# A scan kernel's last stage: three of image 0's six z tiles are made by TensorE at the end of the scan, and their silus come first on ScalarE

## The chip, the cores and the metric

One core of one Trainium2 chip. The metric is the device time of one execution in microseconds. The times in this document are medians of several runs; the profile is of one execution.

## What is computed

Two layers are applied one after the other to an image batch x of 4 x 32 x 32 pixels with 192 channels (384 inside a layer). All arithmetic is float32.

```
# layer 0 (xn = group norm of x)
x_val, z = xn @ W_in split in two                 # 384 channels each
u  = silu(depthwise 3x3 conv of x_val + conv_b)
y  = sum of four selective scans of u (rows, columns, both directions)
y  = layer_norm(y) * gamma + beta
x  = x + (y * silu(z)) @ W_out
# layer 1 (xn = group norm of the new x)
p  = depthwise 3x3 conv of (xn @ W_in1 + b_in1)
m  = p + 0.25 * (exponential averages of p: right, left, down, up)
x  = x + layer_norm(m) @ W_out1 + b_out1
```

The part that the change touches is silu(z) of layer 0 for the first half of image 0.

## The kernel before

The data lie channel-major: 384 inner channels are three tiles of 128 partitions (tile c), 192 model channels are two tiles of 96. A half image is 512 pixels, which is what one PSUM bank holds of a tile. The engines run hand-written instruction lists, one per engine, tied by semaphores; each list is executed in its order, so a waiting instruction holds up all that stands behind it on its engine.

There are three stages, each a block with a barrier at its end at which all engines must arrive (line 426 in the profile):

- *Load, normalise and convolve* (`load_normalise_and_convolve`). It leaves the convolved tiles in `u` and the normalised image 0 in `t.xz`.
- *The scan* (`selective_scans`). Its rows are run in a loop whose length depends on the data: each engine runs `head(c)` for row c, then waits for flags that VectorE writes (`judge`, lines 877 and 880), loads them into a register and so learns whether there is another row. In this execution three rows are run, and the long part `rest` for one of them only. A row ends on VectorE with four additions into `y` (line 853). TensorE's last work in a row is the score matmul (line 766); after it, it only waits for the flags. The scan's sums `ps_y` lie in PSUM banks 0 to 2.
- *The last stage* (`gate_mix_and_project`). Layer norm of layer 0, the gate, the projection and all of layer 1. Its parts are numbered by half images: n = 0 to 7 are the eight half images of layer 0, 8 to 15 those of layer 1.

The start of the last stage, which the change touches:

- VectorE first sets up constants (`mark_segments` and `mixing_kernels`, lines 1864 to 1801) and then runs `centre(0)` to `centre(3)`, which subtract the mean of each pixel (lines 1746 and 1748), `scale(0, 0)` and `scale(0, 1)` (line 1756) and `apply_gate(0, 0)` (line 1764).
- TensorE makes the means by a matmul with a matrix of equal weights: `mean(0)` and `mean(1)` (line 1478, six matmul records each), `mean(2)` and `mean(3)` (line 1484; each waits until the centre before it is done, and `mean(2)` for `centre(1)`), and the variances (line 1493 for n = 0 and 1, line 1497 for 2 and 3). Between them stand the z tiles (`z`, line 1506): z(j, half, c) multiplies `t.xz` by the weights, two matmuls (four records) into one of two ring banks. A z tile may be made only when the silu of the one two places before it has been read (`ring_read`). `shift_of_beta` (line 1585) waits for `centre(3)`. `project_gate` (line 1515) multiplies the gated half image by W_out.
- ScalarE squares the centred tiles (`squares`, lines 1190 and 1194), takes the reciprocal standard deviation as exp(-0.5 ln(var)) (`reciprocal_std`, lines 1204 and 1206) and the silus (`silu_z`, line 1261). Silu, and ln with exp, need different tables, and `load_tables` (line 1183) stands wherever the list goes from one to the other. `scale_output_weights` (line 1211) waits for `shift_of_beta`.
- GpSimd adds the three tiles for the means and the squares (lines 1133 to 1143).
- SyncE loads x again (line 1114).

A table `RING` lists the order in which tiles pass through the two ring banks; item p goes to bank p modulo 2.

Of the kernel before, what the change touches and what calls it, by code (L numbers as in the profile page):

```python
# [25 lines left out]
P = 128  # L26
# [12 lines left out]
LATE = 5  # L39
SETUP = 6  # L40
# [378 lines left out]
def selective_scans(nc, t, sems, u, y):  # L419
# [6 lines left out]
    with ExitStack() as ctx:  # L426
# [91 lines left out]
        def rows(eng, head, rest, within=False):  # L518
# [206 lines left out]
        def _(pe):  # L725
# [43 lines left out]
            def rest(c, part):  # L769
# [233 lines left out]
def gate_mix_and_project(nc, t, sems, d, out, y, u):  # L1003
# [16 lines left out]
    RING = ("z000 z001 z002 z010 z011 z012 z100 z101 z102 z110 z111 z112 l000 l001 l020 l021 l010 l011 z200 z201 z202 "  # L1020
            "z210 z211 z212 z300 z301 z302 z310 l100 l101 l120 l121 z311 z312 l110 l111 l200 l201 l220 l221 l210 l211 "
            "p2200 p2201 p2210 p2211 l300 l301 l320 l321 p2000 l310 l311 p2001 p2010 p2011 p3200 p3201 p3210 p3211 p3000 "
            "p3001 p3010 p3011 p3100 p3101 p3110 p3111").split()
# [6 lines left out]
    with ExitStack() as ctx:  # L1030
        sem = lambda what: ctx.enter_context(nc.semaphore(f"t_{what}"))
        sb = lambda what, shape: ctx.enter_context(nc.sbuf_tensor(f"t_{what}", shape, F32))
        psum = lambda what, shape: ctx.enter_context(nc.psum_tensor(f"t_{what}", shape, F32))
# [20 lines left out]
        ring = psum("ring", [P, 2, NX])  # L1054
        conv_ps = psum("conv_ps", [P, 2, ROWS, WW])
# [8 lines left out]
            sem("scaled"), sem("gated"), sem("projected"), sem("weighed"), sem("out_read"))  # L1064
        xz_ready, xn_ready, ring_ready, ring_read = sem("xz_ready"), sem("xn_ready"), sem("ring_ready"), sem("ring_read")
# [5 lines left out]
        ema_steps = [[sem(f"ema_{axis}_steps{i}") for i in range(LAST)] for axis in "wh"]  # L1071
# [26 lines left out]
        def mean_place(n):  # L1098
            return conv_bank[n % 2] if at_end(n) else mean_ps[:, :]

        def var_place(n):
            return ring[:, n % 2, :] if n >= END else out_banks[:, n, :] if n < 2 else var_ps[:, :]
# [78 lines left out]
        def _(act):  # L1181
# [138 lines left out]
            load_tables(SILU)  # L1320
            squares(0)
            squares(1)
            silu_z(0, 0, 0)
# [4 lines left out]
            load_tables(SILU)  # L1328
            silu_z(0, 0, 1, 2)
# [727 lines left out]
```

## Time and profile before

| what | value |
|---|---|
| median of 3 runs | 627.09 us (626.51 to 627.61) |
| the profiled execution, its time | 626.66 us |
| its span, first to last instruction | 624.8 us |
| TensorE busy | 530.1 us (85%) |
| VectorE busy | 521.5 us (83%) |
| ScalarE busy | 339.7 us (54%) |
| GpSimd busy | 156.3 us (25%) |
| mean granted TensorE clock | 0.859 of full |
| scan ends, last stage begins | 279.2 us |

### The profile page before, as it was taken

The numbers are of one execution on the slowest core, as the hardware profiler recorded it, in microseconds if no ns is written. First come the engines' busy times: TensorE is split into PE (matmuls) and PEld (weight loads), VectorE is DVE, ScalarE is ACT, GpSimd is POOL, SyncE is SP. The second block draws the span as 40 slices with busy tenths as digits, with TensorE's granted clock in tenths as the row PEclk, the third lists the DMA queues.
The fourth block names the chain that finished last, engine by engine and source line by source line (L and its number), as shares of the span: only waits on it lengthen the run. The fifth ranks groups of instructions, "written<-read, shape, count | busy, mean of one in ns | idle before, by whom it ended". The sixth has DMA issues, their size and how long they took to land.

```text
span 624.8 us, 5048 instructions
## 1 busy us (share of the span) xinstructions
PE 530.1 (85%) x1452; PEld 263.0 (42%) x1452; DVE 521.5 (83%) x527; ACT 339.7 (54%) x509; POOL 156.3 (25%) x126
## 2 busy tenths in 40 slices
PE   7999999567479974628997998899999889778995
PEld 6444444133247751303442443344444544546542
DVE  2999999799787769995657999899899999999443
ACT  3446544467866617675869745734571843732440
POOL 5000000102576702035606220000620033215200
PEclk7999999756575555658999997999999899998999
DMA  9200000000000000007000000000000000010102
GB/s 245 68 1 0 1 1 0 0 0 2 1 1 0 0 4 0 0 8 195 0 1 0 1 0 1 0 1 0 2 0 0 1 1 0 1 50 11 40 16 86
DMA packets 3748, 11.50 MB, mean 18 GB/s; under 512 B 412, under 2 KB 808, under 8 KB 3720
## 3 DMA queue, kind: packets, MB, share of 16 engines
q1 hardware_dynamic: 2960, 9.87, 5.9%
q10 hardware_dynamic: 760, 1.30, 0.8%
q8 instruction: 13, 0.21, 0.1%
q14 instruction: 15, 0.12, 0.1%
HBM read 8.02 MB, written 3.15 MB: 18 GB/s over the span
## 4 chain that ended last, share of the span: by engine, by line
PE 25%; DVE 23%; issue 4%; ACT 2%; DVEq 0%; ACTq 0%
DVE y L1780 11%; PE t_out_ps L1515 8%; PE t_ring L1506 6%; PE t_conv_ps L1575 2%; DVE t_ema_h L1786 2%; PE t_conv_ps L1478 2%; DVE t_ema_w L1786 2%; PE t_ring L1564 2%; PE t_conv_ps L1615 1%; DVE y L1748 1%; DVE y L1756 1%; DVE y L1764 1%; PE t_mean_ps L1484 1%; DVE u L1861 1%; PE t_conv_ps L1536 1%
## 5 line engine op out<-in xcount | busy, mean ns | idle before, releaser
L1780 DVE SCALAR_TENSOR_TENSOR y<-t_pad,inner_params,y 128x1024 f32<-128x1024 f32 x64 | 92.6, 1452 | 1.6
L280 DVE SCALAR_TENSOR_TENSOR u<-c_pad,inner_params,u 128x1024 f32<-128x1024 f32 x64 | 82.2, 1284 | 2.2
L1515 PE MATMUL t_out_ps<-y,inner_params 128*96 128x512 f32 x180 | 80.0, 594 | 2.9 <-DVE y L1764 1.8
L1575 PE MATMUL t_conv_ps<-t_pad,t_diag 128*128 128x512 f32 x144 | 62.6, 592 | 0.0
L1133 POOL TENSOR_TENSOR t_sum_y<-y 128x512 f32<-128x512 f32 x12 | 21.3, 1774 | 164.4 <-DVE y L1844 141.3
L197 PE MATMUL banks<-c_ten_pad,c_diag 128*128 128x512 f32 x128 | 55.9, 593 | 0.0
L1506 PE MATMUL t_ring<-xz,model_params 96*128 96x512 f32 x96 | 47.0, 634 | 4.4 <-ACT t_gate L1261 4.4
L1515 PEld LDWEIGHTS t_out_ps<-y,inner_params 128*96 128x96 f32 x180 | 28.9, 163 | 48.7 <-issue 46.2
L1564 PE MATMUL t_ring<-t_xn,model_params 96*128 96x512 f32 x96 | 43.6, 598 | 2.1 <-ACT t_pad L1271 2.0
L575 POOL TENSOR_TENSOR ssm_drive<-ssm_drive,ssm_dtu 128x528 f32<-128x528 f32 (+1 forms) x15 | 38.4, 2563 | 25.8 <-DVE ssm_drive L938 25.8
L186 PE MATMUL banks<-xn,model_params 96*128 96x512 f32 x96 | 43.2, 607 | 0.0
L779 PE MATMUL banks<-ssm_hc,inner_params 128*128 128x176 f32 (+1 forms) x90 | 34.7, 554 | 9.4 <-DVE ssm_hc L952 9.4
L752 PE MATMUL banks<-ssm_xd,ssm_half_ident 44*128 44x176 f32 (+2 forms) x36 | 19.4, 638 | 26.7 <-ACT ssm_xd L607 16.6
L1575 PEld LDWEIGHTS t_conv_ps<-t_pad,t_diag 128*128 128x128 f32 x144 | 27.2, 189 | 34.7 <-issue 34.7
L197 PEld LDWEIGHTS banks<-c_ten_pad,c_diag 128*128 128x128 f32 x128 | 24.0, 189 | 29.8 <-issue 29.8
L1141 POOL TENSOR_TENSOR t_sum_square<-t_square 128x512 f32<-128x512 f32 x12 | 18.1, 1506 | 72.3 <-PE t_var_ps L1497 37.8
L1748 DVE TENSOR_TENSOR y<-y,t_mean_ps 128x1536 f32<-128x1536 f32 x12 | 21.0, 1749 | 14.5 <-PE t_mean_ps L1484 14.5
L779 PEld LDWEIGHTS banks<-ssm_hc,inner_params 128*128 128x128 f32 x90 | 24.2, 309 | 18.0 <-DVE ssm_hc L952 12.3
L1506 PEld LDWEIGHTS t_ring<-xz,model_params 96*128 96x128 f32 x96 | 18.9, 201 | 28.4 <-issue 28.4
L584 POOL TENSOR_SCALAR y<-u,inner_params 128x1024 f32<-128x1024 f32 x3 | 3.3, 1117 | 106.7 <-SPq L426 106.7
L1615 PE MATMUL t_conv_ps<-t_kernels,t_gate 128*128 128x128 f32 x160 | 22.8, 303 | 6.9 <-DVE y L1850 5.5
L186 PEld LDWEIGHTS banks<-xn,model_params 96*128 96x128 f32 x96 | 18.8, 197 | 23.3 <-issue 23.3
(193 smaller groups left out, 1036.2 us busy)
## 6 DMA issues: line engine op xcount, KB each, us to landing
u<-in_x SPq DMA_DIRECT2D x4, 768.0 KB, 10.1
xn<-in_x SPq DMA_DIRECT2D x3, 768.0 KB, 15.4
out<-u SPq DMA_DIRECT2D x3, 768.0 KB, 4.3
inner_params<-in_inner_params SPq DMA_DIRECT2D x1, 769.0 KB, 9.1
out<-u SPq DMA_DIRECT2D x2, 384.0 KB, 3.0
model_params<-in_model_params ACTq DMA_DIRECT2D x2, 288.0 KB, 8.4
xn<-in_x ACTq DMA_DIRECT2D x1, 384.0 KB, 5.6
xn<-in_x SPq DMA_DIRECT2D x1, 384.0 KB, 4.9
```

Source lines behind the costliest of these rows:

```text
L186: last = pe.matmul(ring[:, place, :], t.w_in0[:, k, c * P:(c + 1) * P], x[:, k, b, cols(half)], start=(k == 0), stop=(k == MT - 1))
L197: last = pe.matmul(conv_ps[:, half, :, :], diag[:, k, :], padded(b, TEN)[:, half * ROWS + i:(half + 1) * ROWS + i, j:j + WW], start=(k == ...
L280: dve.scalar_tensor_tensor(out, window, t.conv_w0[:, c, k:k + 1], out, ALU.mult, ALU.add).then_inc(taps_done[c], 1)
L575: pool.tensor_tensor(here, here, dtu[:, :, :, lo:hi], ALU.mult).then_inc(driven[1], 1)
L779: last = pe.matmul(ps_y[:, k, :, lo:hi], t.ident, hc(hi - lo)[:, k, :, :], start=first, stop=closes, skip_group_check=True)
L1506: last = pe.matmul(ring[:, item % 2, :], t.w_in0[:, k, DI + c * P:DI + (c + 1) * P], xz[:, k, cols(half)], start=(k == 0), stop=(k == MT - 1))
L1515: last = pe.matmul(place[:, m, :], w[:, k, m * MP:(m + 1) * MP], part(b, half, k), start=(k == 0), stop=(k == CT - 1))
L1564: last = pe.matmul(ring[:, item % 2, :], t.w_in1[:, k, c * P:(c + 1) * P], xn[:, k, cols(half)], start=(k == 0), stop=(k == MT - 1))
L1575: last = pe.matmul(conv_ps[:, half, :, :], diag[:, k, :], pad[TEN][:, half * ROWS + di:(half + 1) * ROWS + di, dj:dj + WW], start=(k == 0) ...
L1615: last = pe.matmul(conv_bank[q // 4][:, (q % 4) * P:(q % 4 + 1) * P], by_pixel[:, axis, q, :], kernels[:, axis, :], start=True, stop=True)
L1748: dve.tensor_tensor(lines(b, half), lines(b, half), mean_ps[:, None, :].broadcast_to([P, CT, NX]), ALU.subtract).then_inc(centred, CT)
L1780: dve.scalar_tensor_tensor(here, window, t.conv_w1[:, c, k:k + 1], here, ALU.mult, ALU.add).then_inc(taps_done[c], 1)
```

## The change

It does four things.

1. When TensorE has left the loop over the scan's rows, it waits until the sums' banks and the loop's other readers are done, and multiplies image 0's first three z tiles (half 0, tiles 0 to 2) into PSUM banks 0, 1 and 2. For this the loop also counts its rows and its additions in registers. This is still ahead of the barrier.
2. The last stage takes its banks as parts of the same PSUM tensor, in the same places: banks 0, 1 and 2 are its `mean_ps`, `var_ps` and the first of `out_ps`. TensorE waits there by a new semaphore `early_read` before it first writes to each of them.
3. ScalarE's list of the last stage begins with the three silus. The two places at which they stood are empty, and one `load_tables(SILU)` moves from ahead of `scale_output_weights` to behind `squares(3)`.
4. TensorE's list of the last stage no longer has `z(0, 0, 0)` and `z(0, 0, 1, 2)`; the three names leave `RING`.

A bookkeeping of semaphores in `ema_forward` is written more generally (its counts stay the same), and a call is indented so that the PSUM tensor lives on; both are left out below.

```diff
+EARLY = ((0, 1, 2),)
...
@@ selective_scans, rows @@
                     else:
                         head(c)
                         load()
+                    eng.reg_alu(done, done, 1, ALU.add)
             eng.nop()
+            return eng.snap(done)
@@ selective_scans, TensorE @@
                 add_up(last_job)
-
+                pe.reg_alu(rests_added, rests_added, NDIR, ALU.add)
+
+            rests_added = pe.alloc_register("rests_added")
+            pe.reg_mov(rests_added, 1)
             pe.sem_inc(xdbl_ready, 1)
             project_dt(0)
             pe.wait_ge(setup, CT + SETUP)
-            rows(pe, head, rest)
+            total, rests = rows(pe, head, rest), pe.snap(rests_added)
+            pe.wait_ge(pre_copied, CT * total + CT)
+            pe.wait_ge(xd_copied, 2 * total + 2)
+            pe.wait_ge(weighed[0], CT * total)
+            pe.wait_ge(rest_added, rests)
+            for half in range(len(EARLY)):
+                for c in range(CT):
+                    for k in range(MT):
+                        pe.matmul(t.banks[:, EARLY[half][c], :], t.w_in0[:, k, DI + c * P:DI + (c + 1) * P],
+                                  t.xz[:, k, half * NX:(half + 1) * NX], start=(k == 0), stop=(k == MT - 1))
@@ gate_mix_and_project @@
-    RING = ("z000 z001 z002 z010 z011 z012 z100 z101 z102 z110 z111 z112 l000 l001 l020 l021 l010 l011 z200 z201 z202 "
+    RING = ("z010 z011 z012 z100 z101 z102 z110 z111 z112 l000 l001 l020 l021 l010 l011 z200 z201 z202 z210 z211 z212 "
...
-        mean_ps, var_ps = psum("mean_ps", [P, NX]), psum("var_ps", [P, NX])
-        out_banks = psum("out_ps", [P, MT, NX])
+        mean_ps, var_ps, out_banks, ring = t.banks[:, 0, :], t.banks[:, 1, :], t.banks[:, 2:4, :], t.banks[:, 4:6, :]
...
@@ ScalarE @@
             def silu_z(j, half, *tiles):
                 for c in tiles:
+                    if j == 0 and half == 0:
+                        act.activation(gate[:, half, c, :], t.banks[:, EARLY[half][c], :], ACT.Silu).then_inc(early_read, 1)
+                        continue
...
             load_tables(SILU)
+            silu_z(0, 0, 0, 1, 2)
             squares(0)
             squares(1)
-            silu_z(0, 0, 0)
             squares(2)
             load_tables(EXP_AND_LN)
             reciprocal_std(0)
             reciprocal_std(1)
-            load_tables(SILU)
-            silu_z(0, 0, 1, 2)
             scale_output_weights()
             squares(3)
+            load_tables(SILU)
             silu_z(0, 1, 0, 1)
@@ TensorE, mean and variance @@
+                    if n == 2:
+                        pe.wait_ge(early_read, 1)
...
+                    if n == 0:
+                        pe.wait_ge(early_read, n + 3)
...
+                    if n == 2:
+                        pe.wait_ge(early_read, 2)
@@ TensorE, shift_of_beta and the list @@
+                pe.wait_ge(early_read, 1)
...
             mean(2)
-            z(0, 0, 0)
             variance(0)
             variance(1)
             mean(3)
-            z(0, 0, 1, 2)
             shift_of_beta()
@@ VectorE, apply_gate @@
-                    dve.wait_ge(ring_read, z_at(j, half, k) + 1)
+                    if j == 0 and half == 0:
+                        dve.wait_ge(early_read, CT * half + k + 1)
+                    else:
+                        dve.wait_ge(ring_read, z_at(j, half, k) + 1)
```

TensorE's list from the end of the scan's last loop to the first variances of the last stage. Before (L766 is the score matmul, L1478 mean(0) and mean(1), L1506 z, L1493 variance(0) and variance(1), L1585 shift_of_beta):

```order
L766 MATMUL banks<-inner_params,ssm_score 1x128 x2
L527 TENSOR_LOAD ssm_flags [waits ssm_flags_ready]
...
L1478 MATMUL t_conv_ps<-y,avg_inner 128x512 x6
L1484 MATMUL t_mean_ps<-t_sum_y,avg_inner 128x512 [waits t_centred,t_sum_y_done]
L1506 MATMUL t_ring<-xz,model_params 128x512 x2
L1493 MATMUL t_out_ps<-t_ema_w,avg_inner 128x512 [waits t_squared] x6
L1484 MATMUL t_mean_ps<-t_sum_y,avg_inner 128x512 [waits t_centred,t_sum_y_done]
L1506 MATMUL t_ring<-xz,model_params 128x512 x2
L1506 MATMUL t_ring<-xz,model_params 128x512 [waits t_ring_read]
L1506 MATMUL t_ring<-xz,model_params 128x512
L1585 MATMUL t_mean_ps<-inner_params 96x1 [waits t_centred]
```

The same stretch with the change (L824 is the added matmul, L1493 mean(0) and mean(1), L1512 variance(0) and variance(1), L1607 shift_of_beta, L1527 z):

```order
L769 MATMUL banks<-inner_params,ssm_score 1x128 x2
L528 TENSOR_LOAD ssm_flags [waits ssm_flags_ready]
...
L824 MATMUL banks<-xz,model_params 128x512 [waits ssm_rest_added,ssm_weighed_first,ssm_xd_copied]
L824 MATMUL banks<-xz,model_params 128x512 x5
...
L1493 MATMUL banks<-y,avg_inner 128x512 x6
L1501 MATMUL banks<-t_sum_y,avg_inner 128x512 [waits t_early_read,t_centred,t_sum_y_done]
L1512 MATMUL banks<-t_ema_w,avg_inner 128x512 [waits t_squared,t_early_read]
L1512 MATMUL banks<-t_ema_w,avg_inner 128x512 [waits t_squared] x5
L1501 MATMUL banks<-t_sum_y,avg_inner 128x512 [waits t_centred,t_sum_y_done]
L1607 MATMUL banks<-inner_params 96x1 [waits t_centred,t_early_read]
```

Six matmuls moved from between the means to ahead of the barrier, and the variances and `shift_of_beta` now follow the means directly.

ScalarE's list at the start of the last stage, from its third table load in the kernel before (L1183 loads tables, L1261 is a silu, L1211 `scale_output_weights`, L1194 `squares(3)`, L1204 the ln of `reciprocal_std(2)`):

```order
L1183 ACT_TABLE_LOAD
L1261 ACTIVATE t_gate<-t_ring 128x512 [waits t_ring_ready] x2
L1211 ACTIVATE inner_params<-inner_params 128x192 [waits t_shift_product]
L1211 ACTIVATE inner_params<-inner_params 128x192 x2
L1194 ACTIVATE t_square<-y 128x1536 [waits t_sum_square_done,t_centred]
L1261 ACTIVATE t_gate<-t_ring 128x512 [waits t_ring_ready] x2
L1183 ACT_TABLE_LOAD
L1204 ACTIVATE t_rstd<-t_var_ps,gn_eps 128x512 [waits t_var_ready]
```

With the change:

```order
L1224 ACTIVATE inner_params<-inner_params 128x192 [waits t_shift_product]
L1224 ACTIVATE inner_params<-inner_params 128x192 x2
L1207 ACTIVATE t_square<-y 128x1536 [waits t_sum_square_done,t_centred]
L1196 ACT_TABLE_LOAD
L1277 ACTIVATE t_gate<-banks 128x512 [waits t_ring_ready] x2
L1196 ACT_TABLE_LOAD
L1217 ACTIVATE t_rstd<-banks,gn_eps 128x512 [waits t_var_ready]
```

The table load now stands behind the squares, directly ahead of the first silu of half 1.

## Rows read from the trace of the kernel before

**Rows 1.** Busy us (records) of PE, PEld, DVE, ACT, POOL by stretch; clock; DMA.

```profile
272.00:279.00 7.00, 0.00 (x0) 0.00 (x0) 6.63 (x10) 5.21 (x7) 0.00 (x0) 0.50 0.00 0
...
286.00:328.00 42.00, 39.93 (x105) 17.45 (x104) 22.57 (x29) 29.93 (x41) 15.77 (x18) 1.00 0.18 43
```

**Rows 2.** Timeline, VectorE, around the barrier (start, us, what, idle before and releaser).

```profile
276.52 2.35 DVE L853 TENSOR_TENSOR y<-ssm_gate,y 128x384 f32 x3
279.46 0.91 DVE L1864 MEMSET u<- 128x1024 f32 x1 [0.58 <-PEq L426]
...
284.77 1.87 DVE L1746 TENSOR_TENSOR y<-y,t_conv_ps 128x512 f32<-128x512 f32 x3
287.60 1.88 DVE L1746 TENSOR_TENSOR y<-y,t_conv_ps 128x512 f32<-128x512 f32 x3 [0.97 <-PE t_conv_ps L1478]
290.83 1.75 DVE L1748 TENSOR_TENSOR y<-y,t_mean_ps 128x1536 f32<-128x1536 f32 x1 [1.35 <-PE t_mean_ps L1484]
298.56 1.75 DVE L1748 TENSOR_TENSOR y<-y,t_mean_ps 128x1536 f32<-128x1536 f32 x1 [5.98 <-PE t_mean_ps L1484]
```

**Rows 3.** Timeline, TensorE matmuls, end of the scan and start of the last stage.

```profile
266.83 1.44 PE L766 MATMUL banks<-inner_params,ssm_score 128*1 128x128 f32 x6
279.21 8.35 PE L1478 MATMUL t_conv_ps<-y,avg_inner 128*128 128x512 f32 x12 [10.94 <-PEq L426]
289.63 1.10 PE L1484 MATMUL t_mean_ps<-t_sum_y,avg_inner 128*128 128x512 f32 x2 [2.07 <-DVE y L1746]
290.56 1.88 PE L1506 MATMUL t_ring<-xz,model_params 96*128 96x512 f32 x4
292.28 5.32 PE L1493 MATMUL t_out_ps<-t_ema_w,avg_inner 128*128 128x512 f32 x12
...
298.29 3.60 PE L1506 MATMUL t_ring<-xz,model_params 96*128 96x512 f32 x8
301.73 1.10 PE L1585 MATMUL t_mean_ps<-inner_params 128*96 128x1 f32 x12
...
307.07 1.88 PE L1506 MATMUL t_ring<-xz,model_params 96*128 96x512 f32 x4
...
326.82 1.02 PE L1484 MATMUL t_mean_ps<-t_sum_y,avg_inner 128*128 128x512 f32 x2
```

**Rows 4.** The barrier's own instructions: who arrives when (line 426, engine queues).

```profile
L426 PEldq DRAIN  x1: 13/13/13, 271.9 to 271.9; - x1
```

**Rows 5.** Two stretches in which TensorE starts at the half clock, and its clock after.

```profile
227.00:234.00 7.00, 6.58 (x24) 4.50 (x25) 4.59 (x8) 0.72 (x1) 0.00 (x0) 0.50 0.02 5
234.00:235.00 1.00, 1.00 (x5) 0.52 (x4) 1.00 (x2) 0.71 (x2) 0.00 (x0) 1.00 0.00 0
...
279.00:285.00 6.00, 5.79 (x7) 2.53 (x8) 5.24 (x7) 1.28 (x1) 5.64 (x5) 0.50 0.82 188
285.00:286.00 1.00, 1.00 (x3) 0.38 (x2) 1.00 (x3) 0.53 (x1) 1.00 (x4) 0.91 1.04 254
```

**Rows 6.** Timeline, ScalarE, first squares of the last stage, and from its third table load.

```profile
285.47 1.82 ACT L1190 ACTIVATE t_ema_w<-y 128x512 f32<-128x512 f32 x3 [4.71 <-DVE y L1746]
...
299.00 1.28 ACT L1183 ACT_TABLE_LOAD   x1
300.30 0.60 ACT L1261 ACTIVATE t_gate<-t_ring 128x512 f32<-128x512 f32 x1
...
302.87 1.15 ACT L1211 ACTIVATE inner_params<-inner_params 128x192 f32<-128x192 f32 x3 [0.34 <-PE t_mean_ps L1585]
303.92 1.47 ACT L1194 ACTIVATE t_square<-y 128x1536 f32<-128x1536 f32 x1
305.30 0.57 ACT L1261 ACTIVATE t_gate<-t_ring 128x512 f32<-128x512 f32 x1
```

**Rows 7.** Timeline, TensorE, first matmul after a jump back in the scan's loop.

```profile
227.42 2.06 PE L752 MATMUL banks<-ssm_xd,ssm_half_ident 44*128 44x512 f32 x2 [2.64 <-issue]
```

**Rows 8.** Timeline, TensorE, around the half-clock stretch of 384 to 391 us.

```profile
384.26 7.01 PE L1506 MATMUL t_ring<-xz,model_params 96*128 96x512 f32 x8 [2.29 <-ACT t_gate L1261]
```

More of the change, by code:

```diff
@@ L1032, in gate_mix_and_project @@
         sb = lambda what, shape: ctx.enter_context(nc.sbuf_tensor(f"t_{what}", shape, F32))
-        psum = lambda what, shape: ctx.enter_context(nc.psum_tensor(f"t_{what}", shape, F32))
         whole_u = u[:, :, :, :, :].rearrange("p b k h w -> p (b k h w)")
@@ L1050, in gate_mix_and_project @@
             sb(what, [MP, MT]) for what in ("group_neg", "group_ln", "group_rstd", "offset", "shift"))
-        mean_ps, var_ps = psum("mean_ps", [P, NX]), psum("var_ps", [P, NX])
-        out_banks = psum("out_ps", [P, MT, NX])
+        mean_ps, var_ps, out_banks, ring = t.banks[:, 0, :], t.banks[:, 1, :], t.banks[:, 2:4, :], t.banks[:, 4:6, :]
         out_ps = out_banks[0:MP, :, :]
-        ring = psum("ring", [P, 2, NX])
-        conv_ps = psum("conv_ps", [P, 2, ROWS, WW])
+        conv_ps = t.banks[:, 6:8, :].rearrange("p a (h w) -> p a h w", w=WW)
         group_ps = conv_ps[0:MP, 0, 0, 0:MT]
@@ L1064, in gate_mix_and_project @@
             sem("scaled"), sem("gated"), sem("projected"), sem("weighed"), sem("out_read"))
+        early_read = sem("early_read")
         xz_ready, xn_ready, ring_ready, ring_read = sem("xz_ready"), sem("xn_ready"), sem("ring_ready"), sem("ring_read")
@@ L1070, in gate_mix_and_project @@
         conv_ready, conv_read, turned_ready = sem("conv_ready"), sem("conv_read"), [sem(f"turned_ready{c}") for c in VEC]
-        ema_steps = [[sem(f"ema_{axis}_steps{i}") for i in range(LAST)] for axis in "wh"]
+        ema_steps = [[sem(f"ema_{axis}_steps{i}") for i in range(NB)] for axis in "wh"]
         mixed_rows, mixed_columns = sem("mixed_rows"), [sem(f"mixed_columns{k}") for k in range(CT)]
@@ L1098, in mean_place @@
         def mean_place(n):
-            return conv_bank[n % 2] if at_end(n) else mean_ps[:, :]
+            return conv_bank[n % 2] if at_end(n) else mean_ps
         def var_place(n):
-            return ring[:, n % 2, :] if n >= END else out_banks[:, n, :] if n < 2 else var_ps[:, :]
+            return ring[:, n % 2, :] if n >= END else out_banks[:, n, :] if n < 2 else var_ps
         def rstd_place(n):
@@ L1811, in ema_forward @@
                         dve.wait_ge(taps_done[c], len(TAPS) * (i + 1))
-                    if i and axis:
-                        dve.wait_ge(mixed_columns[c], i)
-                    elif i:
-                        dve.wait_ge(mixed_rows, mixed_before(i - 1) + ON_DVE[i - 1].index(c) + 1)
+                    earlier = max((b for b in range(i) if c in ON_DVE[b]), default=None)
+                    if earlier is not None and axis:
+                        dve.wait_ge(mixed_columns[c], earlier + 1)
+                    elif earlier is not None:
+                        dve.wait_ge(mixed_rows, mixed_before(earlier) + ON_DVE[earlier].index(c) + 1)
                     source = turned[:, c, :, :] if axis else y[:, i, c, :, :]
@@ L2019, in stages @@
         selective_scans(nc, t, sems, u, y)
-    gate_mix_and_project(nc, t, sems, d, out, y, u)
+        gate_mix_and_project(nc, t, sems, d, out, y, u)
 _SOURCES = {"conv_w0": "L0_conv_conv_w", "conv_w1": "L1_conv_conv_w", "w_x": "L0_conv_W_x", "a_log": "L0_conv_A_log",
```

6 lines of the change are left out of this document (3 added, 3 removed).

## The prediction

> **What bounds the kernel now.** I read the busy time by stretch first, then the timeline of each engine from the end of the scan to 328 us, then the barrier's own instructions. In the scan's last 7 us VectorE works all the time and TensorE not at all [rows 1]: TensorE's last matmul starts at 266.83 and its next one, `mean(0)`, at 279.21 [rows 3]. VectorE's last addition ends at 276.52 + 2.35 = 278.87 [rows 2], so the barrier opens some 0.34 us behind the last engine, and that engine is VectorE. TensorE had arrived there at 271.9 [rows 4]: it has about 7 us to give. From 286 to 328 us it is the other way round: TensorE is busy for 39.93 of 42 us and VectorE for 22.57 [rows 1]. VectorE's gaps there (0.97, 1.35 and 5.98 us) all end with a mean that TensorE made late [rows 2]. So in this stretch the order and the amount of TensorE's work set the time, and what is taken out of it can count.
>
> **The change, part by part.** The unit is the record: 12 records of mean take 5.16 us at the full clock (0.43 each) and 0.86 each at the half clock.
>
> *Added ahead of the barrier: six matmuls, 12 records.* They start when TensorE has left the loop, at 271.9 plus some register arithmetic and four waits. What they wait for is over by then: the additions of `rest` belong to an earlier row, and the copies and weighings of the last row come before the flags. The extra is between 0 and the 2.64 us that TensorE once needs with nothing but its own sequencer in the way [rows 7]; this is straight code, so I take 0.6: start at 272.5. TensorE's clock is then at the half level [rows 1]. In two stretches that begin there it rose 6.6 us (227.42 to 234.0) and 6.0 us (279.21 to 285.2) after the first matmul [rows 3, 5, 7]. I take 6.3 us: 7.3 records in them, the other 4.7 in 2.0 us, the end at 280.8. With what stands between an engine's end and the next block (0.34, and a little for a matmul's tail), `mean(0)` starts at 281.2 and not at 279.21. **The barrier now waits for TensorE, and everything behind it starts 2.0 us later: +2.0.** The cover of these matmuls, VectorE's last additions, ends 1.9 us too early.
>
> *Gained behind it: the clock.* `mean(0)` and `mean(1)` took 8.4 us to the first use of the last one, because 6.0 us of it were at the half clock. Now the clock is up from the start, since a pause of 2.07 us ahead of `mean(2)` did not lower it either [rows 3], and they take 5.2. But `centre(0)` does not profit: VectorE sets up constants for 5.3 us behind the barrier (279.46 to 284.77) and went from them into `centre(0)` with no wait [rows 2]. It starts at 286.8. Only the 0.97 us that VectorE waited ahead of `centre(1)` go: `mean(1)` is there at 286.4. **-0.97.** Of 3.2 us of matmul time won, 2.2 end as idle time of TensorE.
>
> *Removed: `z(0, 0, 0)`.* It stood between `mean(2)` and the variances, 290.56 to 292.28, on the way to `mean(3)`, for which VectorE waited 5.98 us. The squares that the variances need are ready in time (they follow `centre(1)` by 0.7 us, and the variances last 5.2). **-1.72.** `centre(3)` starts at 298.56 + 2.0 - 0.97 - 1.72 = 297.9.
>
> *Removed: `z(0, 0, 1, 2)`.* It took 298.29 to 301.73, that is 3.44 us, between `mean(3)` and `shift_of_beta`. The latter waits for the end of `centre(3)`, now 297.9 + 1.75, so it starts at 299.75 in place of 301.73, 1.98 us earlier; 0.69 of that was won already. **-1.29**, and 2.15 us of the 3.44 become a wait of TensorE for VectorE.
>
> *Moved on ScalarE.* The three silus run behind the barrier while ScalarE has nothing to do: it waited 4.71 us for the first square [rows 6]. They cost nothing, 1.8 us under that cover. The number of table loads stays the same, but one comes to stand behind `squares(3)`. ScalarE goes from `shift_of_beta` 1.98 us earlier into `scale_output_weights` and the squares, which end at 303.92 + 1.47 - 1.98 = 303.4. The load takes 1.30 to the next instruction, the silu of z(0, 1, 0) 0.57 [rows 6]: it has been read at 305.3. `z(0, 1, 2)` waits for just that and started at 307.07 [rows 3]; TensorE alone would be there at 305.1, and goes on at 305.4. **+0.31.** From here TensorE is without a pause until `mean(4)` at 327 us as it was before, [rows 3], and VectorE waits for that mean.
>
> *At nothing:* the new waits on `early_read` (the silus are over by 284.5, six us before `mean(2)` asks), the registers in the loop (three rows, behind engines whose queues are full), the banks, whose places are the same, and the ring's other parity.
>
> Sum: 2.0 - 0.97 - 1.72 - 1.29 + 0.31 = **-1.7 us** at 328 us. Behind that the lists are those of before, and nothing in them is tied to a fixed time (the reload of x starts at the barrier too, and is first used far behind its landing), so the end moves by the same. Against the profiled execution this gives 626.66 - 1.7 = 625.0; the median of the runs lies 0.4 above it, so 627.09 - 1.7 = **625.4 us**. About 0.2%, 1.25 us, is what a measurement can tell here.
>
> **Where a page says otherwise.** Load and next instruction take 1.30 us together in the row above. The Trainium skill (ScalarE: Activation LUTs, section What ACT_TABLE_LOAD costs) counts 1.28 us for the load and a further 1.38 us of drain at each change of set; by that, as an estimate from the page, the moved load would cost 1.36 more and the sum would be -0.3. In this trace the drain does not show, and I go by the row.
>
> **The rivals.**
>
> *A. As above, -1.7.* What is least sure is the barrier's shift, which enters one to one; 6.0 and 6.6 us to the rise differ by only 0.3 in it, a start at 271.9 or 273.5 by -0.6 or +1.0. So A spans 624.5 to 626.6.
>
> *B. The clock rises much earlier, or is up.* At the full clock all 12 records end at 272.5 + 5.2 = 277.7, ahead of VectorE, and the barrier stays where it was: -3.7, 623.4. With a rise after 3 us it is -3.2 or so. Against it: neither stretch shows less than 6.0. The Trainium skill (TensorE: Matmul & The Clock Gate, Part 1) says that how many matmuls of a kernel run at the low clock differs from run to run; by that the 6.3 us are themselves a draw. The rows here, 6.0 and 6.6, differ little.
>
> *C. The gain is won at 328 and lost or not passed on later.* TensorE falls to the half clock again while it is the engine waited for: eight records took 7.01 us where 3.44 would do, behind a pause of 2.29 [rows 8]. If the shifted program gets more matmuls into such a stretch, or one more stretch, that costs 1 to 3 us; if it gets fewer, it gains as much. The same cost comes from a table load that takes longer at its new place (up to one more load, 1.3). Either way about 626.5, no change.
>
> *D. Slower: TensorE holds the barrier too long.* If the clock does not rise before the barrier, the 12 records take 10.3 us and end at 282.8: the shift is 4.1, the sum +0.4, 627.5, still no change. It becomes slower than can be overlooked when the shift passes 4.9 us, so when the added matmuls end after 283.6. That needs a late start as well: with the 2.64 us of rows 7 and no rise they end at 285.4, the shift is 6.7 and the time 627.09 + 3.0 = 630.1. Such a wait of the sequencer comes with a jump back in a loop, and here is none; the clock has risen in both stretches of which I show rows. But a start late by 2.6 with a rise is +0.9 on its own.
>
> *E. The change does not do what it says.* TensorE might be held by one of the four waits until VectorE is through with the row, and then the matmuls are not hidden at all. The counts speak against it: none of them counts VectorE's last additions. Its time is that of D.
>
> **How the numbers follow.** A 0.55, B 0.12, C 0.20, D and E 0.13, of which 0.07 are clearly slower. Faster by over 0.2% is most of A (its part below 625.8, four fifths: 0.43), B, and a little of C where the half-clock stretches fall well (0.02): 0.57. Slower by over 0.2% is 0.07 of D and E and 0.02 of C at its dearest, 0.09. The rest, 0.34, is no change. The range reaches from close to B's middle case, 623.7, to D without a late start, 627.6; outside lie the end of B and the worse half of D.
>
> **What the profile would show.** The 12 added records start at 272.3 to 272.7, 0.86 us apart, then 0.43 from about 278.8; TensorE is the last at the barrier, VectorE waits 2 us there. The first matmul of the last stage is at 281.2 with the clock at 1.00; VectorE has no gap ahead of `centre(1)`, one of about 4.3 us and not 5.98 ahead of `centre(3)`; TensorE has a new gap of 2 us ahead of `shift_of_beta` that ends with `centre(3)`, and a small one ahead of `z(0, 1, 2)` that ends with a silu. `mean(4)` comes 1.7 us earlier. The prediction is wrong if the barrier's shift is under 1 or over 3.5 us, if `centre(3)` is not what `shift_of_beta` waits for, or if `mean(4)` is 1.7 earlier and the end is not.

## The result and the profile after

The changed kernel takes 629.02 us (median of 21 runs, 624.73 to 631.58) against 625.65 us for the kernel before in the same job (21 runs, 622.26 to 627.80): a ratio of 1.0056, 95% interval 1.0040 to 1.0073. It is slower by 3.4 us where 1.7 less were forecast, and it lies above the forecast range of 623.7 to 627.6 us. (The forecast started from 627.09 us, the median of 3 runs; the median of 21 runs of the same kernel is 1.4 us lower.)

| what | before | after |
|---|---|---|
| the profiled execution, its time (span) | 626.66 (624.8) | 629.38 (627.5) us |
| TensorE busy | 530.1 | 532.3 us |
| VectorE's last addition of the scan ends | 278.87 | 280.23 us |
| `mean(0)` starts, behind VectorE's end | 0.34 | 1.00 us |
| `mean(4)` starts, behind VectorE's end | 47.95 | 49.63 us |

The last two rows count from VectorE's last addition, because that comes up to 3 us earlier or later from one execution to the next: in the profiles of the changed kernel and of its variants below it ends between 277.33 and 280.23 us. So 1.36 us of the later barrier in this profile stood there before the added work could hold anything up.

TensorE's timeline in the changed kernel, from the end of the scan to `mean(7)` (start, us, what, idle before and releaser); it answers to [rows 3]. L824 is the added work, L1493 `mean(0)` and `mean(1)`, L1501 the later means, L1512 `variance(0)` and `variance(1)`, L1607 `shift_of_beta`, L1527 z, L1536 `project_gate`:

```profile
273.55 7.38 PE L824 MATMUL banks<-xz,model_params 96*128 96x512 f32 x12 [4.20 <-issue]
281.23 5.39 PE L1493 MATMUL banks<-y,avg_inner 128*128 128x512 f32 x12 [0.31 <-PEq L427]
290.57 1.42 PE L1501 MATMUL banks<-t_sum_y,avg_inner 128*128 128x512 f32 x2 [3.95 <-issue]
291.79 6.73 PE L1512 MATMUL banks<-t_ema_w,avg_inner 128*128 128x512 f32 x12
298.35 1.02 PE L1501 MATMUL banks<-t_sum_y,avg_inner 128*128 128x512 f32 x2
301.38 1.99 PE L1607 MATMUL banks<-inner_params 128*96 128x1 f32 x12 [2.01 <-DVE y L1768]
303.24 6.18 PE L1527 MATMUL banks<-xz,model_params 96*128 96x512 f32 x8
...
329.86 1.02 PE L1501 MATMUL banks<-t_sum_y,avg_inner 128*128 128x512 f32 x2
...
337.62 7.09 PE L1536 MATMUL banks<-y,inner_params 128*96 128x512 f32 x12 [1.82 <-DVE y L1787]
...
348.44 1.26 PE L1501 MATMUL banks<-t_sum_y,avg_inner 128*128 128x512 f32 x2 [2.01 <-DVE y L1768]
```

The order is the one that was meant. But the durations after the idle stretches are not those of [rows 3]: the variances take 6.73 and not 5.32, `shift_of_beta` 1.99 and not 1.10, eight records of z 6.18 and not 3.60. The windows of the same execution say why (us, busy us and records of PE, PEld, DVE, ACT, POOL, then the granted clock, DMA share, GB/s):

```profile
281.00:287.00 6.00, 5.39 (x12) 2.20 (x12) 5.22 (x7) 2.86 (x4) 5.62 (x5) 1.00 0.80 197
287.00:291.00 4.00, 0.43 (x1) 0.30 (x2) 3.47 (x6) 3.48 (x6) 2.91 (x9) 1.00 1.03 245
291.00:294.50 3.50, 3.50 (x6) 1.36 (x5) 1.75 (x1) 0.68 (x2) 0.00 (x0) 0.53 1.03 245
294.50:301.00 6.50, 4.87 (x12) 1.89 (x10) 1.52 (x1) 4.85 (x6) 5.33 (x5) 0.99 0.08 21
301.50:308.00 6.50, 6.50 (x18) 3.90 (x19) 5.76 (x10) 4.40 (x6) 2.21 (x3) 0.50 0.01 3
308.00:315.00 7.00, 7.00 (x17) 2.80 (x16) 2.26 (x2) 5.46 (x7) 4.48 (x4) 0.98 0.00 0
```

The clock is up behind the barrier, as forecast. TensorE is then through with `mean(0)` and `mean(1)` and has 0.43 us of work in the next 4 us. From 291.2 the granted clock is 0.50 of full, the lower of the two levels; it rises, TensorE idles 2.01 us ahead of `shift_of_beta`, and it falls again. In the kernel before, the window from 286 to 328 has a clock of 1.00 throughout [rows 1]; here it is 0.88:

```profile
286.00:328.00 42.00, 36.04 (x82) 15.68 (x81) 24.46 (x30) 25.85 (x33) 17.75 (x21) 0.88 0.22 54
```

VectorE and the barrier, the answer to [rows 2] and [rows 4]:

```profile
277.83 2.40 DVE L868 TENSOR_TENSOR y<-ssm_gate,y 128x384 f32 x3
281.48 0.91 DVE L1888 MEMSET u<- 128x1024 f32 x1 [1.24 <-PEq L427]
...
286.81 3.66 DVE L1766 TENSOR_TENSOR y<-y,banks 128x512 f32<-128x512 f32 x6
292.10 1.75 DVE L1768 TENSOR_TENSOR y<-y,banks 128x1536 f32<-128x1536 f32 x1 [1.63 <-PE banks L1501]
299.48 1.75 DVE L1768 TENSOR_TENSOR y<-y,banks 128x1536 f32<-128x1536 f32 x1 [5.62 <-PE banks L1501]
```

```profile
L427 PEldq DRAIN  x1: 7340/7340/7340, 273.6 to 273.6; - x1
L427 ACTq DRAIN  x1: 1810/1810/1810, 278.1 to 278.1; - x1
L427 DVEq DRAIN  x1: 1061/1061/1061, 279.2 to 279.2; - x1
```

TensorE's drain is the last to end (273.6 + 7.34 = 280.9): it holds the barrier now. The gap of 0.97 us ahead of `centre(1)` is gone (six records without idle time). The gap ahead of `centre(3)` was to shrink to 4.3 us and is 5.62.

### The profile page after: what moved, and what is told of

Read it like the earlier page. It is cut to its first block, busy times and chain, and to the rows that moved or that the text cites. A ratio compares the mean times of both kernels' runs of the same rounds, so it can differ in the third digit from the quotient of the medians.

```text
span 627.5 us, 5055 instructions
## 1 busy us (share of the span) xinstructions
PE 532.3 (85%) x1452; PEld 260.8 (42%) x1452; DVE 520.8 (83%) x527; ACT 339.7 (54%) x509; POOL 156.3 (25%) x126
## 4 chain that ended last, share of the span: by engine, by line
PE 29%; DVE 18%; issue 4%; ACT 3%; POOL 1%; DVEq 0%; ACTq 0%; POOLq 0%
PE banks L1536 9%; DVE y L1803 8%; PE banks L1596 5%; PE banks L1527 5%; PE banks L1585 4%; DVE t_ema_h L1809 2%; DVE t_ema_w L1809 2%; PE banks L1637 1%; DVE y L1768 1%; PE banks L1501 1%; PE banks L1512 1%; PE banks L1493 1%; PE banks L1557 1%; DVE y L1776 1%; DVE y L1787 1%
## 5 line engine op out<-in xcount | busy, mean ns | idle before, releaser
L1536 PE MATMUL banks<-y,inner_params 128*96 128x512 f32 x180 | 81.7, 604 | 2.9 <-DVE y L1787 1.8
L1596 PE MATMUL banks<-t_pad,t_diag 128*128 128x512 f32 x144 | 62.6, 592 | 0.0
L198 PE MATMUL banks<-c_ten_pad,c_diag 128*128 128x512 f32 x128 | 58.7, 617 | 0.0
L1536 PEld LDWEIGHTS banks<-y,inner_params 128*96 128x96 f32 x180 | 29.3, 165 | 49.9 <-issue 47.5
L1585 PE MATMUL banks<-t_xn,model_params 96*128 96x512 f32 x96 | 46.6, 633 | 3.6 <-ACT t_pad L1287 2.2
L1527 PE MATMUL banks<-xz,model_params 96*128 96x512 f32 x84 | 40.7, 629 | 3.5 <-ACT t_gate L1277 3.5
L1596 PEld LDWEIGHTS banks<-t_pad,t_diag 128*128 128x128 f32 x144 | 27.2, 189 | 34.7 <-issue 34.7
L1768 DVE TENSOR_TENSOR y<-y,banks 128x1536 f32<-128x1536 f32 x12 | 21.0, 1750 | 14.4 <-PE banks L1501 14.4
L1585 PEld LDWEIGHTS banks<-t_xn,model_params 96*128 96x128 f32 x96 | 19.1, 202 | 27.5 <-issue 25.1
L1637 PE MATMUL banks<-t_kernels,t_gate 128*128 128x128 f32 x160 | 21.5, 292 | 6.9 <-DVE y L1874 5.5
```

The costliest lines, as they stand in the source:

```text
L198: last = pe.matmul(conv_ps[:, half, :, :], diag[:, k, :], padded(b, TEN)[:, half * ROWS + i:(half + 1) * ROWS + i, j:j + WW], start=(k == ...
L1527: last = pe.matmul(ring[:, item % 2, :], t.w_in0[:, k, DI + c * P:DI + (c + 1) * P], xz[:, k, cols(half)], start=(k == 0), stop=(k == MT - 1))
L1536: last = pe.matmul(place[:, m, :], w[:, k, m * MP:(m + 1) * MP], part(b, half, k), start=(k == 0), stop=(k == CT - 1))
L1585: last = pe.matmul(ring[:, item % 2, :], t.w_in1[:, k, c * P:(c + 1) * P], xn[:, k, cols(half)], start=(k == 0), stop=(k == MT - 1))
L1596: last = pe.matmul(conv_ps[:, half, :, :], diag[:, k, :], pad[TEN][:, half * ROWS + di:(half + 1) * ROWS + di, dj:dj + WW], start=(k == 0) ...
L1637: last = pe.matmul(conv_bank[q // 4][:, (q % 4) * P:(q % 4 + 1) * P], by_pixel[:, axis, q, :], kernels[:, axis, :], start=True, stop=True)
```

## The experiments

Two theories stood against each other after the result. *Clock:* the barrier and the removed work do what the sum said, but TensorE, with its work gone and its clock up early, idles ahead of `mean(2)` and of `shift_of_beta`, its clock falls, and what follows takes up to twice as long. *Barrier or bookkeeping:* the late barrier, or the counters and waits in the scan, cost more than counted. In the quoted texts the first is T1 and the barrier T2; T3 puts the loss into the scan and the stage ahead of it. The texts quoted were on record before each run.

A *filler* is a matmul whose result nobody reads. `fill(place, n)` issues n times two matmuls (four records) with constant operands into a bank that is free at that point; it adds idle work and leaves nothing out.

### The changed kernel once more (x0_again), no edit

> The changed kernel once more, on the same chip as the three below, with a second profile. Theory T1 (clock): the changed kernel makes TensorE idle for about 4 us between mean(1) and mean(2) and for 2 us ahead of shift_of_beta; its clock then falls to the half level within the next 20 us, and the matmuls of that stretch take some 4 to 5 us longer. Theory T2 (barrier): the clock is incidental, and the time is lost because the barrier opens later. Theory T3 (elsewhere): the first stage and the scan themselves have become longer (the barrier opened 2.0 us later in the first profile, of which 1.4 us was there before VectorE's last addition). All expect about 1.005 of the kernel before. T1 expects half-clock time between 285 and 312 us again, T2 none in particular, T3 a VectorE that ends the scan at 280 us or later and not at 278.9.

Measured: 629.21 us (627.05 to 631.39, 12 runs) against 626.13 (35 runs of before on that chip), ratio 1.0054 (1.0031 to 1.0077). The loss repeats. The two falls repeat too, at somewhat other times. VectorE's last addition ends at 277.73, earlier than in the kernel before and not at 280 or later, as T3 would have it:

```profile
279.83 5.39 PE L1493 MATMUL banks<-y,avg_inner 128*128 128x512 f32 x12 [0.31 <-PEq L427]
289.16 2.04 PE L1501 MATMUL banks<-t_sum_y,avg_inner 128*128 128x512 f32 x2 [3.94 <-issue]
291.00 6.95 PE L1512 MATMUL banks<-t_ema_w,avg_inner 128*128 128x512 f32 x12
297.79 1.02 PE L1501 MATMUL banks<-t_sum_y,avg_inner 128*128 128x512 f32 x2
300.82 1.79 PE L1607 MATMUL banks<-inner_params 128*96 128x1 f32 x12 [2.01 <-DVE y L1768]
302.47 6.39 PE L1527 MATMUL banks<-xz,model_params 96*128 96x512 f32 x8
```

### Fillers in the two new pauses (x1_fill)

```diff
             mean(1)
+            fill(0, 1)
             mean(2)
...
             mean(3)
+            fill(0)
             shift_of_beta()
```

Here the fillers multiply `xz` by the weights as a z tile does, eight records in the first pause and four in the second, into the ring's banks.

> The changed kernel plus twelve idle records: TensorE repeats the matmuls of two z tiles (8 records, 3.4 us) between mean(1) and mean(2), and of one (4 records, 1.7 us) between mean(3) and shift_of_beta, into ring banks that are not yet in use. They fill the two pauses and delay nothing. T1: the clock stays at the full level from 281 to 328 us, mean(4) comes about 4.5 us sooner behind the barrier than in the changed kernel (44 us after it and not 48.6), and the time is 4 us under the changed kernel's, a ratio of 0.997 to 0.999 to the kernel before. T2 and T3: no gain, 1.005; if the added work were in the way, 1.01.

Measured: 625.32 us (619.11 to 627.50), ratio 0.9961 (0.9927 to 0.9995). Twelve records of useless work turn a loss of 3.1 us into a gain of 0.8 against 626.13 by the medians, 2.4 by the ratio. TensorE's timeline in it:

```profile
279.46 5.39 PE L1493 MATMUL banks<-y,avg_inner 128*128 128x512 f32 x12 [0.31 <-PEq L427]
284.69 3.60 PE L1534 MATMUL banks<-xz,model_params 96*128 96x512 f32 x8
288.80 1.10 PE L1501 MATMUL banks<-t_sum_y,avg_inner 128*128 128x512 f32 x2 [0.52 <-issue]
289.73 5.31 PE L1512 MATMUL banks<-t_ema_w,avg_inner 128*128 128x512 f32 x12
294.88 1.02 PE L1501 MATMUL banks<-t_sum_y,avg_inner 128*128 128x512 f32 x2
295.74 1.88 PE L1534 MATMUL banks<-xz,model_params 96*128 96x512 f32 x4
297.91 1.15 PE L1613 MATMUL banks<-inner_params 128*96 128x1 f32 x12 [0.29 <-DVE y L1776]
298.92 3.68 PE L1527 MATMUL banks<-xz,model_params 96*128 96x512 f32 x8
```

The variances are back at 5.31, `shift_of_beta` at 1.15, z at 3.68, and the clock stays up from the barrier to 331:

```profile
287.00:331.00 44.00, 41.65 (x107) 17.45 (x106) 29.55 (x30) 32.84 (x44) 20.61 (x20) 1.00 0.14 35
```

`mean(4)` comes 46.30 us behind VectorE's end; it was 47.95 before. That is the forecast -1.7 (measured -1.65), once the clock is held. The barrier is as late here as in x0_again (2.13 and 2.10 us behind VectorE's end), so the late barrier by itself does not make the loss. In this one profile the 1.65 us do not reach the end: the clock falls at 331.4 behind another pause, and the last instruction comes 346.0 us behind VectorE's end, as in the kernel before. That the time is lower is shown by the 12 timed runs, not by this profile.

### The counters and waits alone, in the kernel before (x3_counts)

```diff
+                    eng.reg_alu(done, done, 1, ALU.add)
...
+                pe.reg_alu(rests_added, rests_added, NDIR, ALU.add)
...
-            rows(pe, head, rest)
+            total, rests = rows(pe, head, rest), pe.snap(rests_added)
+            pe.wait_ge(pre_copied, CT * total + CT)
+            pe.wait_ge(xd_copied, 2 * total + 2)
+            pe.wait_ge(weighed[0], CT * total)
+            pe.wait_ge(rest_added, rests)
```

> The kernel before plus only the bookkeeping of the change in the scan: the registers that count rows and additions, and TensorE's four waits behind its loop. No matmul moves. T1 and T2: 1.000, within 0.1%. T3: 1.002 to 1.005, and a scan that ends 1 us or more later.

Measured: 625.99 us, ratio 0.9992 (0.9965 to 1.0018). The bookkeeping costs nothing that can be measured; its interval lies wholly below that of the changed kernel. Its profile shows the same chain without the change: the clock rises 2.9 us after the start of `mean(0)` and not 6.0, the 12 records of `mean(0)` and `mean(1)` take 6.80 and not 8.35 us, the pause ahead of `mean(2)` grows from 2.07 to 2.56 us, the clock falls, and `mean(4)` is 0.6 us later than before.

### The changed kernel without the added matmuls (x4_noz)

The loop over `EARLY` at line 821 with its 12 records is left out; the silus then read what the scan left in the banks, so z of the first half of image 0 is not computed. The barrier is VectorE's again, and all the rest of the change stays.

> The changed kernel without the twelve records at the end of the scan; the z values of the first half of image 0 are not computed (the silus read what the scan left in the banks). The barrier opens as in the kernel before, mean(0) and mean(1) are at the half clock again, so TensorE's pause ahead of mean(2) is 2 us as it was. T1: the clock stays up behind 285 us or falls less, the removed z tiles gain 2.7 us (1.72 + 1.3 - 0.3), ratio 0.995 to 0.997; the whole price of the change is then the barrier (2 us, less 1) and the clock (4 to 5). T2: the same gain of 2.7, but the changed kernel is then only 2 us above this one; measured difference 2 us for T2, 5 to 6 us for T1. T3: 1.002 or more.

Measured: 626.05 us, ratio 0.9998 (0.9974 to 1.0023). The barrier opens 0.34 us behind VectorE as before. `mean(0)` and `mean(1)` run at the half clock, TensorE therefore idles only 2.02 us ahead of `mean(2)`, and nothing falls until 332:

```profile
279.45 8.02 PE L1488 MATMUL banks<-y,avg_inner 128*128 128x512 f32 x12 [10.32 <-PEq L427]
289.49 1.10 PE L1496 MATMUL banks<-t_sum_y,avg_inner 128*128 128x512 f32 x2 [2.02 <-issue]
...
298.60 1.15 PE L1602 MATMUL banks<-inner_params 128*96 128x1 f32 x12 [2.01 <-DVE y L1763]
...
332.09 7.09 PE L1531 MATMUL banks<-y,inner_params 128*96 128x512 f32 x12 [1.82 <-DVE y L1782]
```

`mean(4)` is 45.21 us behind VectorE's end, 2.74 less than before; the sum without the barrier's two terms gives 2.70. Yet the median is that of before. Part of the gain goes at 332, where `project_gate(1, 0)` takes 7.09 us; in the profile of before it took 5.39 behind the same pause of 1.82 us. So with no late barrier at all, and work removed, the gain does not reach the end. Neither forecast held: T1 wanted a ratio of 0.995 to 0.997 and 5 to 6 us between this kernel and the changed one, T2 wanted 2 us; it is 3.2 us (626.05 and 629.21). Alone, this run does not decide between the two; the fillers do, which leave the late barrier in place and still take the loss away.

### One filler, and four (x7_first, x6_fill4)

```diff
             mean(1)
+            fill(ring[:, 0, :], 2)
             mean(2)
...
             mean(3)
+            fill(conv_bank[1])
             shift_of_beta()
...
             group_variances(0)
+            fill(conv_bank[1])
             project_gate(1, 0)
...
             mean(6)
+            fill(conv_bank[1])
             mean(7)
```

x6_fill4 has all four lines, x7_first only the first.

> The changed kernel plus only the first filler: 8 idle records (3.4 us) between mean(1) and mean(2); the pause of 2 us ahead of shift_of_beta stays. T1 (clock): no half-clock stretch at 287 to 295 us, so the variances take 5.3 us again; the one behind the pause ahead of shift_of_beta may still come, in some executions. Between the changed kernel (1.0054) and the one with both fillers (0.996): 0.997 to 1.002. If only the 4 us pause matters, 0.996; if only the 2 us pause does, 1.003.

> The changed kernel plus fillers in all four pauses of TensorE before 345 us: 8 records ahead of mean(2), 4 ahead of shift_of_beta, 4 ahead of project_gate(1, 0), 4 ahead of mean(7). T1: the clock stays at the full level from 281 to 380 us, also where the kernel with two fillers fell for 3.4 us behind the pause of 1.8; another 1 to 2 us, ratio 0.992 to 0.995 to the kernel before. If pauses of 2 us don't matter: 0.996, as with two fillers.

Measured: one filler 625.87 us, ratio 0.9994 (0.9964 to 1.0023); four 624.24 us (622.25 to 625.20), ratio 0.9961 (0.9941 to 0.9982), against 626.54 of before on that chip. With the first pause alone filled, the first fall is gone and a fall follows the second pause (`shift_of_beta` at 300.30, waited 2.01):

```profile
287.00:303.00 16.00, 13.48 (x41) 6.17 (x40) 10.44 (x13) 10.42 (x16) 10.55 (x17) 1.00 0.56 135
303.00:306.50 3.50, 3.50 (x5) 1.35 (x4) 3.50 (x6) 2.89 (x3) 0.98 (x1) 0.51 0.00 0
306.50:330.00 23.50, 23.50 (x57) 9.65 (x55) 12.59 (x15) 17.06 (x24) 7.48 (x6) 1.00 0.00 0
```

With all four filled the clock stays up for 105 us, from the barrier to 384:

```profile
279.00:384.00 105.00, 101.15 (x246) 42.48 (x245) 81.95 (x75) 72.86 (x93) 39.86 (x36) 1.00 0.12 31
```

This version has the lowest median: 2.3 us under the kernel before on one chip, its interval wholly below 1, its profiled execution 623.22 us. Here the gain reaches the end of the profile: the last instruction comes 342.5 us behind VectorE's end, 3.5 less than before. The fillers of two pauses and of four gave the same ratio; the two later ones bring nothing that these runs separate, and the forecast of 0.992 to 0.995 was missed, though the interval reaches into it. With one filler the ratio lies where it was forecast, but its interval overlaps that of two.

### The same fillers in the kernel before (x8_old_fill)

Four records in each of its three pauses (ahead of `mean(2)`, `project_gate(1, 0)` and `mean(7)`).

> The kernel before plus fillers in its own three pauses there: 4 records ahead of mean(2), 4 ahead of project_gate(1, 0), 4 ahead of mean(7). T1: in the profiled execution its clock did not fall in this stretch, in others it did; the average gain is small, 0.997 to 1.000. If the pauses of 2 us cost the kernel before as much as the changed one, 0.993; if fillers are in the way, over 1.001.

Measured: 626.24 us, ratio 0.9996 (0.9975 to 1.0018). The profile before had no half-clock stretch behind these pauses, and filling them gives nothing. With the same fillers the changed kernel of x6_fill4 takes 2.0 us less (624.24) on that chip: the gain of the filled kernels is the change's own, not the fillers'.

### Useful work in the first pause (x5_gap_work)

```diff
             mean(1)
+            z(0, 1, 0, 1)
             mean(2)
...
             shift_of_beta()
-            z(0, 1, 0, 1)
             variance(2)
```

Their silus on ScalarE move behind `squares(1)`, which saves two table loads.

> The changed kernel with useful work in the first pause: z(0, 1, 0) and z(0, 1, 1) are made between mean(1) and mean(2) and their silus follow squares(1), so one pair of table loads goes. TensorE is then free 3.4 us earlier than VectorE has gated the first half image, and a pause of some 4 us comes to stand ahead of project_gate(0, 0). T1: the clock stays up until 302 us and falls behind the new pause: the gain is in part lost again, 0.998 to 1.003. If pauses don't matter and only TensorE's amount of work does: 0.996 or less.

Measured: 629.57 us, ratio 1.0054 (1.0026 to 1.0082): as slow as the change. The pause was moved, not filled:

```profile
290.19 1.10 PE L1499 MATMUL banks<-t_sum_y,avg_inner 128*128 128x512 f32 x2 [0.52 <-issue]
291.12 5.31 PE L1510 MATMUL banks<-t_ema_w,avg_inner 128*128 128x512 f32 x12
...
301.25 1.88 PE L1525 MATMUL banks<-xz,model_params 96*128 96x512 f32 x4
308.94 7.02 PE L1534 MATMUL banks<-y,inner_params 128*96 128x512 f32 x12 [5.81 <-DVE y L1785]
```

`mean(3)` comes in time, but `project_gate(0, 0)` needs VectorE's scaled and gated tiles, and TensorE has nothing left to do meanwhile: it idles 5.81 us, the clock falls, and the projection takes 7.02 for 5.31. The fall was forecast, its price was not: the pause was to be some 4 us and the ratio 0.998 to 1.003. A second fall, at 336.2 near the end of a pause of 1.82 us, adds to it in this profile.

### Half-clock stretches, side by side

From the granted clock in each kernel's one profiled execution, between 285.2 us (the last rise behind the barrier, that of before) and 360 us. The fourth column counts to the last instruction of the profile:

| kernel | stretches at the half clock | `mean(4)` behind VectorE's end | end behind VectorE's end | ratio |
|---|---|---|---|---|
| before | none | 47.95 | 346.0 | 1 |
| x8_old_fill | none | 47.94 | 346.0 | 0.9996 |
| x3_counts | 290.1 to 293.5 | 48.58 | 346.4 | 0.9992 |
| after | 291.2 to 294.6, 301.4 to 308.3, 339.0 to 342.4, 349.2 to 352.7 | 49.63 | 347.2 | 1.0056 |
| x0_again | 287.5 to 294.3, 301.1 to 307.9 | 51.58 | 349.5 | 1.0054 |
| x5_gap_work | 305.4 to 312.3, 336.2 to 339.6 | 49.80 | 349.2 | 1.0054 |
| x7_first | 303.1 to 306.5 | 47.32 | 345.9 | 0.9994 |
| x4_noz | 332.5 to 336.0 | 45.21 | 345.1 | 0.9998 |
| x1_fill | 331.4 to 334.9 | 46.30 | 346.0 | 0.9961 |
| x6_fill4 | none | 46.17 | 342.5 | 0.9961 |

Each row is a single execution, but for the ratio. All ten have further stretches behind 360 us, which differ too, and so the fourth column does not follow the third. Which of the shorter pauses is followed by a fall differs between them. Ahead of `mean(2)`, 2.07 us in before and 2.02 in x4_noz were not, 2.56 in x3_counts were; ahead of `shift_of_beta`, the same 2.01 us were in after, x0_again and x7_first, and were not in x4_noz and x5_gap_work; ahead of `project_gate(1, 0)`, the same 1.82 or 1.83 us were in after, x1_fill, x4_noz and x5_gap_work, and were not in before, x0_again, x3_counts and x7_first. The two pauses of 3.9 us were followed by one both times, and the one of 5.81 us too.

## Why the prediction was wrong

By its own steps, against the profile after and x1_fill, in which the clock stays up:

- *The barrier, +2.0.* Right in kind: TensorE is the last. Measured behind VectorE's end, `mean(0)` starts at 1.00 us in after, 1.96 to 2.13 us in the five other kernels that have the added records, and 0.34 before: +0.7 in the one, +1.6 to +1.8 in the others. In the profile after it lies under the 1 us that the prediction named as a sign of being wrong. The start of the 12 records was right: forecast 6.37 us ahead of VectorE's end, measured 6.60 to 6.68 in all six. So was, in five of six, the time to the rise (5.9 to 6.1 us for 6.3) and the duration (8.33 to 8.43 us for 8.3); in after the clock rose 4.0 us after the start (277.6) and they took 7.38. That `mean(0)` was forecast at 281.2 and starts at 281.23 in after is luck: VectorE's end was 1.36 us late there, which made up for a shift of the barrier 1.3 us smaller than forecast.
- *The gap ahead of `centre(1)`, -0.97.* Borne out: six records without idle time. `centre(0)`, forecast at 286.8 and found at 286.81, is the same luck. The gap ahead of `centre(3)`, forecast at about 4.3 us, is 4.26 in x1_fill.
- *`z(0, 0, 0)` -1.72, `z(0, 0, 1, 2)` -1.29.* Borne out where the clock holds. From `mean(2)` to `mean(3)` it is 6.08 us in x1_fill and x4_noz for 7.81 before, -1.73; from `mean(3)` to `shift_of_beta` 3.03 for 4.29, -1.26.
- *The moved table load, +0.31.* Right by itself, but a term is missing beside it: from `shift_of_beta` to `mean(4)` it is 25.72 in both, 25.09 before, +0.63. In x1_fill the wait ahead of `z(0, 1, 2)` is worth +0.28 (it starts 1.14 us behind `variance(2)`, before 0.86). Another +0.23 comes ahead of `project_gate(0, 0)` (1.95 us behind `z(0, 1, 2)`, before 1.72), which starts at 305.53 when VectorE's gating has ended at 305.48; the sum had no wait there. The excess is made up by the first terms: up to `mean(2)` the shift is +0.71 in x1_fill where 2.0 - 0.97 = 1.03 was counted. The whole is -1.65 at `mean(4)`, forecast -1.7.
- **The step that failed** stands in *Gained behind it: the clock*: "Now the clock is up from the start, since a pause of 2.07 us ahead of `mean(2)` did not lower it either", and in "2.2 end as idle time of TensorE" and "2.15 us of the 3.44 become a wait of TensorE for VectorE". I took the idle time as free and the clock as unmoved by it. But 2.07 us was the pause of before. The same paragraph adds 2.2 us to it; the changed kernel's is 3.95, which no row that I read had shown harmless. It is this long because `mean(0)` and `mean(1)` run at the full clock while `centre(1)`, behind VectorE's setting up, ends no earlier: in x4_noz, where they start at the half clock, the pause is 2.02 us and no fall follows it. From `mean(2)` to `mean(3)` it is 7.78 us in after and 6.08 in x1_fill, +1.70; from `shift_of_beta` to `mean(4)` 28.48 and 25.72, +2.76. Together +4.46 us at `mean(4)`, which turns the forecast's -1.7 into a loss. In after the early rise keeps 1.13 of it (`mean(2)` comes 10.34 us behind VectorE's end, 11.47 in x1_fill); in x0_again the two stretches are +2.55 and +2.77, and `mean(4)` is 5.3 us later than in x1_fill. Against the kernel before, the fall at 339 adds 1.69 more in after (from `mean(5)` to `mean(6)` 12.51 for 10.82), but x1_fill has the same. Farther on after gets some back: at 384 us the clock of the kernel before falls at the end of a pause of 2.29 us and eight records take 7.01 us, and after, with a pause of 1.38 (its records start at 389.73), takes 3.67 for the same eight. So its end is 1.3 us later than that of before, counted from VectorE's end, and that of x0_again 3.5.
- *The rivals.* C had the mechanism: "If the shifted program gets more matmuls into such a stretch, or one more stretch, that costs 1 to 3 us". It looked for it behind 328 us, by chance of where the stretches fall, and held it to one; the change itself made two, ahead of 328, where TensorE is the engine waited for. It also put C's time at about 626.5, while its own 3 us give 628.4, above the range. B rested on "neither stretch shows less than 6.0": after shows 4.0, worth the 1.13 us above, and x3_counts 2.9, which brought a longer pause and a fall. D, the loss that I priced at 0.07, did not happen: the barrier's shift was 1.8 us at most, far from 4.9. E fell too; none of the four waits held TensorE until VectorE's end.
- The test that I named, "`mean(4)` comes 1.7 us earlier", failed in the profile after (+1.68) and held in x1_fill. That the sum and the outcome lie 5 us apart is the clock's, and the fillers give it back: ratios 1.0054, 0.9994, 0.9961 with none, one and two pauses filled, of which the last two have overlapping intervals.

The Trainium skill (TensorE: Matmul & The Clock Gate, section HAM oscillation) describes matmul bursts with idle gaps between them after which the clock is low again. This case's trace agrees: 3.95 us of idle time, then a granted clock of 0.53 in the 3.5 us from 291.0. It should have been one of the rivals, with a price of its own.

*Open:* what decides whether a pause of about 2 us is followed by a fall. The profiles show both outcomes for the same pause. Nor are the falls shown in every timed run, since only one execution of each kernel has a trace. The mean granted clock of each run fits them in the main: its median is 0.857 for the changed kernel (21 and 12 runs), 0.862 for before (35), 0.866 and 0.867 with two and four pauses filled; but x5_gap_work, as slow as the change, has 0.861. In x4_noz `mean(4)` is 2.74 us early and the median unchanged. Its profile shows 1.7 of that given back at 332 us, 1.6 won at 384 (there its stretch at the half clock lasts 3.4 us, that of before 6.8), and that lost again by a fall at 400.8 that before does not have; its end is 0.9 us early. What the timed runs did is not known.

## What to carry to other kernels

Work taken from TensorE, or done faster, counts only if TensorE does not then stand idle: price each new or longer pause of it by what the matmuls behind it would cost at the half clock, and above all where another engine waits for them. A pause that cannot be filled with useful work can be filled with matmuls into a free bank; here 12 such records turned a loss of 0.5% into a gain of 0.4%. Useful work moved into a pause gained nothing here, since it opened another one farther on.

## What the runs showed of the hardware

- A granted clock of 0.50 came in or just behind the idle stretches of TensorE of 3.94, 3.95 and 5.81 us, and sometimes with those of 1.8 to 2.6 us. It began as early as 3.5 us ahead of the next matmul (305.4, in x5_gap_work's pause, which ends at 308.94) and as late as 2.8 us behind it (303.1 in x7_first, where the pause ended at 300.30). It lasted 3.4 or 6.8 us, and in or across it two records of mean took 1.26 to 2.04 us in place of 1.02 to 1.10.
- The rise came 4.0 us after the first of the added matmuls in after (273.55 to 277.6) and 5.9 to 6.1 us after it in the five other kernels that have them. Where `mean(0)` was the first, it came after 2.9 us (x3_counts), 5.3 (x4_noz) and 6.0 (before, x8_old_fill). I had read 6.0 and 6.6 us from two stretches [rows 5].
- Matmuls that nobody reads hold the clock as well as real ones: eight records over constant data ahead of `mean(2)` (x6_fill4, x7_first) do what eight over the data of z do, whether they are read by nobody (x1_fill) or needed (x5_gap_work).
